# The setup of an attention and transformer kernel in a new order: one pass of statistics, tanh silu, split loads and bias waits

### Which function is being tuned?

```python
def _layernorm(x, axis=-1, eps=1e-05): ...
x = L0_attn_x
x = x + _L0_attn_ref(_layernorm(x, axis=-1), ...)
x = x + _L0_ffn_ref(_layernorm(x, axis=-1), ...)
# in _L0_attn_ref:
pos = jnp.arange(-n + 1, n)[:, None]
h = jax.nn.silu(layernorm(pos @ pb_w0 + pb_b0, pb_ln0_g, pb_ln0_b))
h = jax.nn.silu(layernorm(h @ pb_w1 + pb_b1, pb_ln1_g, pb_ln1_b))
h = h @ pb_w2 + pb_b2
bias = transpose(h[i[:, None] - i[None, :] + (n - 1)], (2, 0, 1))
xn = layernorm(x, ln_g, ln_b)
q = (xn @ Wq) * scale; k, v = split(xn @ Wkv)
sim = q @ k.T; sim = sim + bias   # null key and value in front, causal mask
out = layernorm(softmax(sim) @ v @ Wo, out_ln_g, out_ln_b)
```

### What was edited?

Both norms of x come from one set of statistics: the variance after the first norm is the variance times the square of the first scale, so VectorE computes one scale and one shift for each row, and ScalarE applies them. Silu is computed as h (1 + tanh(h/2)), with the factor of a half in the copy that follows. VectorE's order is the first MLP layer, the statistics and scales of x, the second layer. x, the identity and nine weight loads are issued by ScalarE's queue, and each engine waits for counts of its own. TensorE's and ScalarE's work on x is interleaved with the MLP. Copying NvWo moves from VectorE to ScalarE. The setup block ends without a wait for the bias quarters, and in attention VectorE waits for each quarter at the first group that reads it.

```diff
+            def go(dst, src, on):
+                sp.dma_start(dst, src).then_inc(on, 16)
+
+            pb = lambda name: a["L0_attn_pb_" + name]
+            go(rows[:, 0, :], pb("w0").to_broadcast([P, P]), mlp_ld)
+            go(pos[:, :], dr(c_pos), mlp_ld)
+            go(rows[:, 1, :], bc(pb("b0"), P), mlp_ld)
+            for n, name in enumerate(("ln0_g", "ln0_b", "b1", "ln1_g", "ln1_b")):
+                go(rows[:, 2 + n, :], bc(pb(name), P), ln_ld)
+            go(w1[:, :], pb("w1"), ld)
+            go(w2[:, :], pb("w2"), ld)
+            go(b2c[:, :], column(pb("b2")), ld)
+            go(lng[:, :], column(a["L0_attn_ln_g"]), ld)
+            go(lnb[:, :], column(a["L0_attn_ln_b"]), ld)
+            go(nbias[:, :], bc(a["L0_attn_null_attn_bias"], HEADS), ld)
+            go(og[:, :], bc(a["L0_attn_out_ln_g"], P), ld)
+            go(ob[:, :], bc(a["L0_attn_out_ln_b"], P), ld)
+            go(identb[:, :], dr(c_identb), ld)
+            go(masks[:, :, :], dr(c_masks), ld)
+            go(tab_base[:, :, :, :], dr(c_tab), ld)
             load_attn(sp, a, W, ld_w, 0, 0)
             load_ffn(sp, a, WF, ld_w, 0)
...
                 hs = HEADS // 4
                 src = bass.AP(tensor=bias_rows.tensor, offset=g * hs * (NTOK + P),
                               ap=[[1, P], [NTOK + P, hs], [1, NTOK]])
-                sp.dma_start(bias[:, g * hs:(g + 1) * hs, :], src).then_inc(bl, 16)
-            sp.wait_ge(bl, 64)
-            sp.wait_ge(ld_w, 16 * (ATTN_DMAS + FFN_DMAS))
+                sp.dma_start(bias[:, g * hs:(g + 1) * hs, :], src).then_inc(bl[g], 16)
+
+        SP_LOADS, WEIGHT_LOADS = 11, 9
 
         @block.gpsimd
         def _(pool):
+            pool.memset(warm[:, :], 0.0).then_inc(zero, 1)
             pool.memset(nk_sel[:, :, :], 0.0)
             pool.memset(nv_sel[:, :, :], 0.0).then_inc(zero, 1)
             pool.memset(padded[:, :], NEG).then_inc(zero, 1)
-            pool.wait_ge(zero, 2)
-            pool.wait_ge(ld, 16 * n_ld[0])
+            pool.wait_ge(zero, 3)
+            pool.wait_ge(w_ld, 16 * WEIGHT_LOADS)
...
+            def h_norm():
+
+                for t in range(NT):
+                    last = dve.bn_stats(stats[:, t, :], h[:, t, :])
                 step(last)
-                for t in range(n):
+                for t in range(NT):
                     last = dve.bn_aggr(mv[:, t, :], stats[:, t, :])
                 step(last)
-                step(dve.tensor_scalar(rt[:, 2, 0:n], mv[:, 0:n, 1], eps, None, ALU.add))
-                for s in rsqrt_steps(dve, rt[:, 2, 0:n], rs[:, 0:n], rt[:, 0, 0:n], rt[:, 1, 0:n]):
-                    step(s())
-                for t in range(n):
-                    last = dve.tensor_scalar(dst(t), src(t), mv[:, t, 0:1], rs[:, t:t + 1], ALU.subtract, ALU.mult)
+                step(dve.tensor_scalar(rt[:, 2, 0:NT], mv[:, 0:NT, 1], EPS, None, ALU.add))
+                for make in rsqrt_steps(dve, rt[:, 2, 0:NT], rs[:, 0:NT], rt[:, 0, 0:NT], rt[:, 1, 0:NT]):
+                    step(make())
+                for t in range(NT):
+                    last = dve.tensor_scalar(h[:, t, :], h[:, t, :], mv[:, t, 0:1], rs[:, t:t + 1],
+                                             ALU.subtract, ALU.mult)
                 step(last)
 
-            def affine(dst, g, b):
+            def h_affine(g, b):
 
                 row = lambda r: r.unsqueeze(1).broadcast_to([P, NT, P])
-                step(dve.tensor_tensor(dst, dst, row(g), ALU.mult))
-                dve.tensor_tensor(dst, dst, row(b), ALU.add).then_inc(h_ok, 1)
-
-
-
-            dve.wait_ge(mlp_ld, 16 * n_ld[1])
+                step(dve.tensor_tensor(h[:, :, :], h[:, :, :], row(g), ALU.mult))
+                dve.tensor_tensor(h[:, :, :], h[:, :, :], row(b), ALU.add).then_inc(h_ok, 1)
+
+            def twice_silu(layer):
+
+                dve.wait_ge(th, layer + 1)
+                dve.scalar_tensor_tensor(h[:, :, :], h2[:, :, :], 1.0, h[:, :, :], ALU.add, ALU.mult).then_inc(h_silu, 1)
+
+            def x_stats(tiles):
+
+                for t in tiles:
+                    last = dve.bn_stats(xst[:, t, :], x[:, t, :])
+                step(last)
+
+            def x_scales():
+
+                for t in range(TILES):
+                    last = dve.bn_aggr(xmv[:, t, :], xst[:, t, :])
+                step(last)
+                first, both, nmean, arg = (sxn[:, k, :] for k in range(4))
+                step(dve.tensor_scalar(arg, xmv[:, :, 1], EPS, None, ALU.add))
+                for make in rsqrt_steps(dve, arg, first, xt[:, 0, :], xt[:, 1, :]):
+                    step(make())
+                step(dve.tensor_tensor(arg, first, first, ALU.mult))
+                step(dve.tensor_tensor(arg, arg, xmv[:, :, 1], ALU.mult))
+                step(dve.tensor_scalar(arg, arg, EPS, None, ALU.add))
+                for make in rsqrt_steps(dve, arg, both, xt[:, 0, :], xt[:, 1, :]):
+                    step(make())
+                step(dve.tensor_tensor(both, both, first, ALU.mult))
+                dve.scalar_tensor_tensor(nmean, xmv[:, :, 0], -1.0, both, ALU.mult, ALU.mult).then_inc(xs_ok, 1)
+
+            dve.wait_ge(mlp_ld, 48)
             for t in range(NT):
                 last = dve.scalar_tensor_tensor(h[:, t, :], rows[:, 0, :], pos[:, t:t + 1], rows[:, 1, :],
                                                 ALU.mult, ALU.add)
             step(last)
-            for layer in range(2):
-                if layer:
-                    dve.wait_ge(mm, 1)
-                    row = rows[:, 4, :].unsqueeze(1).broadcast_to([P, NT, P])
-                    step(dve.tensor_tensor(h[:, :, :], banks[1][:, :].rearrange("p (t n) -> p t n", t=NT), row, ALU.add))
-                norm(lambda t: h[:, t, :], lambda t: h[:, t, :], NT)
-                affine(h[:, :, :], rows[:, 2 + 3 * layer, :], rows[:, 3 + 3 * layer, :])
-                if layer == 0:
-                    dve.wait_ge(x_ld, 16)
-                    norm(lambda t: xn[:, t, :], lambda t: x[:, t, :], TILES)
-                dve.wait_ge(ex, 1 + layer)
-                step(dve.tensor_scalar(h2[:, :, :], h2[:, :, :], 1.0, None, ALU.add))
-                step(dve.reciprocal(h2[:, :, :], h2[:, :, :]))
-                dve.tensor_tensor(h[:, :, :], h[:, :, :], h2[:, :, :], ALU.mult).then_inc(h_silu, 1)
-                if layer == 0:
-                    norm(lambda t: xn[:, t, :], lambda t: xn[:, t, :], TILES)
-                    assert step.n == XN_STEPS
-            dve.wait_ge(ld, ALL)
+            h_norm()
+            dve.wait_ge(ln_ld, 80)
+            h_affine(rows[:, 2, :], rows[:, 3, :])
+            dve.wait_ge(x_ld, 16)
+            x_stats(range(0, NT))
+            twice_silu(0)
+            x_stats(range(NT, TILES))
+            x_scales()
+            dve.wait_ge(mm, 1)
+            step(dve.tensor_tensor(h[:, :, :], banks[1][:, :].rearrange("p (t n) -> p t n", t=NT),
+                                   rows[:, 4, :].unsqueeze(1).broadcast_to([P, NT, P]), ALU.add))
+            h_norm()
+            h_affine(rows[:, 5, :], rows[:, 6, :])
+            twice_silu(1)
+            dve.wait_ge(ld, 16 * SP_LOADS)
+            dve.wait_ge(zero, 3)
             dve.wait_ge(mm, 4)
-            dve.wait_ge(zero, 2)
             dve.tensor_scalar(padded[:, P - 1:P - 1 + NTOK], banks[3][0:HEADS, :], b2c[:, 0:1], None, ALU.add).then_inc(padded_ok, 1)
-
-            step(dve.tensor_copy(NvWo[:, :], banks[5][0:HEADS, 0:P]))
             nb = nbias[:, :].unsqueeze(1).broadcast_to([P, TILES, HEADS])
             dve.wait_ge(mm, 5)
-            src = banks[6][:, 0:TILES * HEADS].rearrange("p (t n) -> p t n", t=TILES)
+            src = banks[7][:, 0:TILES * HEADS].rearrange("p (t n) -> p t n", t=TILES)
...
         @block.scalar
         def _(act):
-            act.wait_ge(ld, ALL)
+            def go(dst, src, on):
+                act.dma_start(dst, src).then_inc(on, 16)
+
+            go(x[:, :, :], a["L0_attn_x"].rearrange("b (t p) d -> p (b t) d", p=P), x_ld)
+            go(ident[:, :], dr(c_ident), id_ld)
+            go(Wq[:, :], a["L0_attn_Wq"], w_ld)
+            go(WoA[:, :, :], a["L0_attn_Wo"].rearrange("(q p) n -> p q n", p=P), w_ld)
+            for which in range(2):
+                for e in range(2):
+                    src = a["L0_attn_null_kv"][which:which + 1, :].rearrange("o (d c) -> (o d) c", c=1)
+                    go(nkv[DH * e:DH * e + DH, which:which + 1], src, w_ld)
+            go(Wk2[:, 0:DH], a["L0_attn_Wkv"][:, 0:DH], w_ld)
+            go(Wk2[:, DH:2 * DH], a["L0_attn_Wkv"][:, 0:DH], w_ld)
+            go(Wv[:, :], a["L0_attn_Wkv"][:, DH:2 * DH], w_ld)
+            act.wait_ge(zero, 1)
+            act.activation(warm[:, 1:2], warm[:, 0:1], ACT.Tanh)
+
+            def tanh_half(layer):
+
+                act.wait_ge(h_ok, 1 + layer)
+                act.activation(h2[:, :, :], h[:, :, :], ACT.Tanh, scale=0.5).then_inc(th, 1)
+
+            def copy_h(turned):
+
```

(148 more changed lines are left out.)

### What does the profiler show before the change?

How to read it: one execution, slowest core, us unless ns; L and a number is a source line. 1 busy time by engine, 2 the same in 40 slices (tenths; PEclk the granted TensorE clock), 3 DMA queues, 4 the chain that set the end, 5 groups by cost and what they waited for, 6 DMA issues and landing times. The chain is left out here.

```text
span 2223.2 us, 81907 instructions
## 1 busy us (share of the span) xinstructions
PE 2023.3 (91%) x33762; PEld 1350.3 (61%) x33762; DVE 1824.7 (82%) x4187; ACT 1404.9 (63%) x2922; POOL 1095.4 (49%) x1162
## 2 busy tenths in 40 slices
PE   2899999589999999999999999999999999999984
PEld 2556555346666666666666666666666666666662
DVE  7376777688888988888888888888888898888862
ACT  1476676155666676666766676667666676667653
POOL 0365555266555555555555555555555555555520
PEclk9799999799999999999999999999999999999997
DMA  3200000012322223222242222322223222222220
GB/s 112 77 1 1 1 1 1 1 43 72 98 74 62 62 61 113 74 68 64 61 113 71 62 57 64 111 71 69 69 60 109 67 68 64 62 72 64 65 72 24
DMA packets 116056, 136.80 MB, mean 62 GB/s; under 512 B 50388, under 2 KB 63064, under 8 KB 114920
## 3 DMA queue, kind: packets, MB, share of 16 engines
q1 hardware_dynamic: 115688, 131.58, 22.3%
HBM read 23.87 MB, written 1.09 MB: 11 GB/s over the span
## 5 line engine op out<-in xcount | busy, mean ns | idle before, releaser
L1488 POOL TENSOR_TENSOR b_qk<-b_qk,b_rn 128x512 f32<-128x512 f32 x384 | 388.3, 1042 | 552.4 <-DVE b_rn L183 552.4
L1479 POOL TENSOR_TENSOR b_qk<-b_rot 128x512 f32<-128x512 f32 x384 | 486.3, 1275 | 243.9 <-DVE b_rot L1329 243.8
L1329 DVE TENSOR_TENSOR b_rot<-bank,tab 128x1024 f32<-128x1024 f32 x384 | 462.8, 1221 | 139.8 <-ACT b_sq L1213 135.8
L991 PE MATMUL bank<-W,b_xT 128*128 128x512 f32 x768 | 410.7, 617 | 8.7 <-DVE b_rot L1329 7.2
L1213 ACT ACTIVATE b_sq<-bank 128x512 f32<-128x512 f32 x384 | 230.3, 600 | 224.5 <-PE bank L991 222.9
L1005 PEld LDWEIGHTS bank<-ident,b_qk 128*128 128x128 f32 x1536 | 186.0, 141 | 168.5 <-issue 150.7
L564 POOL TENSOR_TENSOR pr<-pr,rinv 128x128 f32<-128x128 f32 (+3 forms) x256 | 174.8, 720 | 141.9 <-DVE rinv L785 141.9
L1005 PE MATMUL bank<-ident,b_qk 128*128 128x128 f32 x1536 | 235.6, 276 | 9.1 <-POOL b_qk L1488 8.8
L1044 PE MATMUL bank<-W,b_xT 128*128 128x512 f32 x384 | 212.7, 636 | 13.0 <-DVE b_rot L1329 12.7
L1338 DVE TENSOR_REDUCE b_ssq<-b_sq 128x16 f32<-128x1024 f32 x192 | 224.2, 1209 | 0.0
L1242 ACT ACTIVATE b_v<-bank 128x512 f32<-128x512 f32 x192 | 114.7, 598 | 153.4 <-PE bank L1044 153.4
(11 more groups left out here) (151 smaller groups left out, 3435.9 us busy)
## 6 DMA issues: line engine op xcount, KB each, us to landing
b_vp<-b_v SPq DMA_DIRECT2D x576, 128.0 KB
b_vp<-b_v SPq DMA_DIRECT2D x336, 64.0 KB
W<-in_L_ffn_Wqkv SPq DMA_DIRECT2D x6, 1536.0 KB
bias<-bias_rows SPq DMA_DIRECT2D x4, 1024.0 KB, 10.1
W<-in_L_ffn_Wo SPq DMA_DIRECT2D x6, 512.0 KB
b_xs<-y SPq DMA_DIRECT2D x24, 128.0 KB
b_xs<-y SPq DMA_DIRECT2D x24, 127.0 KB
WF<-b_next_WF SPq DMA_DIRECT2D x5, 537.0 KB, 3.6
```

Of the source, the lines that this page charges most:

```text
L991: pe.matmul(PJ[j % 2][:, :], xT[:, t * P:(t + 1) * P], cols(W, i, WSZ, O_QKV + 512 * j, 512), start=True, stop=True).then_inc(qk_mm, 1)
L1329: dve.tensor_tensor(rot2[:, j % 2, :, :].rearrange("p k (h d) -> p k h d", d=DH), PJ[j % 2][:, :].rearrange("p (h d) -> p h d", d=DH).unsq ...
L1479: pool.tensor_tensor(halves(qk[:, t % 2, j, :]), halves(rot2[:, j % 2, 0, :]), halves(rot2[:, j % 2, 1, :])[:, :, ::-1, :], ALU.add).then_ ...
L1488: pool.tensor_tensor(half, half, scale, ALU.mult).then_inc(normd, 1)
```

### How long did it take before?

| | us |
|---|---|
| median of 3 runs | 2228.93 |
| lowest to highest | 2225.82 to 2229.7 |
| the profiled execution | 2225.09 |
| its span | 2223.2 |
| PE busy | 2023.3 (91%) |
| DVE busy | 1824.7 (82%) |
| ACT busy | 1404.9 (63%) |
| POOL busy | 1095.4 (49%) |

### Did it help?

The edit saved 1.1% of the run time.

The changed kernel takes 2203.12 us, the median of 4 runs (2200.99 to 2204.84), against 2228.81 us before: a ratio of 0.9887, 95% interval 0.9874 to 0.99, so 22 to 28 us less. The time lies inside the forecast range. The profiled execution took 2204.84 us with a span of 2203.1 us, 20.1 us under that of before.

What follows compares the result with a forecast made beforehand. The serial setup, 76.2 us before attention, was taken as bound by load counts, VectorE's norms and silu, and the bias-quarter wait; attention starting near 51.5, 24.7 us earlier, gave 2228.9 less 24, 2205 us, range 2197 to 2213.

Steps and rivals of the forecast that it cites:

- the loads: Start of the setup: separate counts and a second queue bring TensorE's start from 21.31 to about 14 us.
- the scales of x: Setup, VectorE after the first silu: statistics and scales of both norms take some 9.5 us, ending at 28.
- the forecast's 18.5: Setup, first MLP layer: the first silu comes at 18.5 us, after TensorE's start at about 14.
- From the second layer's affine to the store: Setup: from the affine at 35 us, tanh, silu, transposes, copy, product and bias add bring the store to 41.5.
- the forecast of TensorE's remaining work: Setup behind the store: about 9 us of values and null scores remain, so the block ends near 51.5.
- The second layer to its affine: Setup, MLP: the second layer to its affine again takes 7 us, ending at 35.
- The wait for bias quarters: Attention: quarters issued by 44.5 us land by 58, before VectorE's first read at about 60, so waiting is free.
- the way to a slower kernel that the prediction named: Setup held beyond 76 us by ScalarE's order and late weights, attention stalling on bias quarters: 2236 us; chance of slower 0.02.
- ScalarE's norming: Setup, second MLP layer: ScalarE's norming of x may delay the tanh by 1 us.
- loading the exponential's table: Attention: the block no longer leaves this table loaded, which may cost one 1.3 us load before the first exponential.
- the gain reaches the end whole: Behind the setup: nothing changes and the setup is serial, so the gain of about 24 us reaches the end.

Runs made afterwards that it cites:

- the second run: The changed kernel once more, nothing edited, beside the kernel before: 2208.54 us, ratio 0.9903.
- the first run: The changed kernel as first measured and profiled, against the kernel before: 2203.12 us, ratio 0.9887.

### Why was the prediction right in the total, and wrong in two of its terms?

**The main cause.** The kernel is 22 to 28 us faster by its first measurement, and 21.1 us (18 to 25) by a second one beside the kernel before on another occasion, because the serial setup is shorter: attention's first product starts at 56.63 us (55.84 in the second run) instead of 76.20. Attention itself keeps its length: from the first to the last read of the bias 304.1 us before, 303.9 in both runs after. At the last bias read the two runs are 21.6 and 20.5 us ahead, 19.6 and 20.4 of that at attention's start.

**Where the 20 us come from.** By stages, in the first run: TensorE's start 2.4 us, from there to the MLP's second layer 6.1, from there to the store of the bias rows 2.5, from the store to attention's start 8.6. With one part undone at a time, attention started later than in the changed kernel run beside it (55.84 us): by 8.0 us when the block waited again for all four bias quarters, by 6.3 with silu by exponential and reciprocal, by 4.9 with both norms of x on VectorE. With all loads in one queue and in the old order it started at 61.51, 4.9 to 5.7 us later than in the two runs of the changed kernel, some 1.5 of it because TensorE worked more slowly behind the store. These add to 24 to 25 us, more than the 19.6 to 20.4 that were gained, so the parts cannot be added up: what one is worth depends on the others. The wait for quarters that nobody needed yet, which take 6.1 to 12.9 us from issue to landing, shows it best. It costs 8.0 us in the changed kernel, but in the kernel before attention started only 3.3 us after the last copy of the values, so that without the wait alone some 3 us would have been gained, an estimate. Two parts were never undone alone: TensorE's and ScalarE's work on x placed between the steps of the MLP, and the separate counts of loads. The whole was 2.8 to 4.2 us slower in the first three of these runs, less than the 7.5 us between four executions of the changed kernel; the order among the parts is read from the timelines, not from the times.

**The step that was mis-sized: the loads.** The prediction had TensorE start at about 14 us, 7 us earlier, thanks to separate counts and a second queue. It started at 18.91 and 18.08, only 2.4 to 3.2 us ahead of 21.31. The last load that TensorE waits for was issued only 4.4 us sooner (13.3 for 17.7 us), since the issues of the four small null_kv loads alone took 6.31 us in ScalarE's queue (2.56 before); and it landed 5.5 us after its issue, where the last one before had taken some 3.6. With separate counts, but one queue and the old order of issue, TensorE started at 22.19: the second queue with its order was worth 3.3 to 4.1 us.

**The other mis-sized step: the scales of x.** The forecast gave VectorE 9.5 us from the first silu to both scales. It took 11.2 (22.79 to 34.00), 1.8 of them since four steps of 16 columns lay under GpSimd's table products and took 0.58 to 0.65 us instead of 0.17. With the tables built later they took 0.17 again.

**How the errors add up.** The forecast had the store leave at 41.5 us; it left at 48.29, 6.8 us later. TensorE's start gave 4.9 of that and the scales 1.7. The first silu ended 3.9 us behind TensorE's start, 0.6 less than forecast if the forecast's 18.5 is the silu's end. From the second layer's affine to the store it took 7.4 us instead of 6.5: the second silu was ready at 42.67, but TensorE was at null scores and turned h only from 43.75. At attention's start the error was 5.1 us, since the forecast of TensorE's remaining work (10 us behind the store) was too long: it was 8.3.

**Steps that held.** The second layer to its affine took 7.0 us. The wait for bias quarters cost nothing: VectorE's first read at 63.41 us was released by TensorE's scores, though the last quarter landed at about 64.4 (its issue at 51.5 plus 12.9) and not by 58 as forecast; only later heads need it. So the way to a slower kernel that the prediction named, attention standing for its bias, did not occur. ScalarE's norming held up the tanh by 0.4 us (affine done at 40.91, tanh at 41.32), where 1 was allowed for.

**A term that was not there.** The prediction charged up to 1.3 us for loading the exponential's table in attention. The changed kernel has one load in the setup, at 13.74 us for 1.28 us, off the path, and none before the first exponential at 64.20: tanh and exponential did not need a reload.
**What held only in part: the gain reaches the end whole.** It held to the last bias read. From there to the first norm of y the changed kernel took 182.5 and 182.9 us, 3 us more than the 179.4 before, and was 18.5 and 17.0 us ahead then. Some 2.2 us of this are 16 products of attention's last group, 4.53 us for 2.37, at a granted clock of 0.66 between 370 and 380 us; whether the change brings this about was not tested. From the first to the last norm of y it took 1626.0 us in one run and 1632.3 in the other, 1627.4 before. By then the two runs were 19.9 and 12.1 us ahead.

**Why the total was near all the same.** By its own terms the setup gained 5 us less than forecast at attention's start (19.6 for 24.7), yet the first measurement came out 25.7 us faster and the second 21.1. The closeness of the first median (2203.12 for 2205) to the forecast is thus partly luck; 17 to 22 us is what the timelines account for up to the layers. The rest of the first 25.7, 4 us or more, stays within the scatter of executions; that the change causes it was neither shown nor excluded.

### What carries over to other kernels?

A block that ends with a wait for a transfer charges whatever of the transfer outlasts the other engines' work, even when its first reader comes later: give each part a count of its own and let the reader wait. The shorter the rest of the block becomes, the more this is worth. Before a second queue is credited with the earlier arrival of a load, look at how long issues take and how long loads take to land when both queues are in use. In a serial stretch, undo the parts one at a time and read their worth from the timeline where the stretch ends; the parts do not add up, and medians of a kernel that is 30 times longer cannot part them.

### What did the runs show of the hardware?

- VectorE's small two-input steps (128x16) took 0.17 us alone and 0.58 to 0.69 us while GpSimd multiplied 128x256 tiles, in the two runs of the changed kernel and in the one with one queue; with GpSimd moved they took 0.17. In the second run of the changed kernel even steps with one input (L178, L179) took 0.69 and 0.65 us. In the first run the four VectorE steps ended at 31.74, 32.43, 33.11 and 33.80 us, and GpSimd's four products at 31.72, 32.40, 33.08 and 33.77. The steps thus read as waiting for the product under way, rather than as working more slowly; no run varied the length of the products to test it. The Trainium skill, "GPSIMD Engine Reference", section "Specifications", says that GpSimd shares its interfaces to the on-chip memory with VectorE and contends with instructions of two such inputs or in a two-port mode. The runs agree for the steps with two inputs; whether those with one input ran in a two-port mode no run shows. The price here was 0.4 to 0.5 us for each step that lay wholly under the products.
- TensorE's pace differed between executions of the setup. At the store, 8 value products took 1.10 us in the first run of the changed kernel (granted clock 1.00 from 47.3 to 48.4 us) and 1.97 with late tables or one queue; 16 of them take 3.65 us where the granted clock is 0.50, the lower of the two levels (1.2 GHz for 2.4). This and the null scores behind it (3.63 us for 16, against 0.96 and 1.79 for 8 each) make the 1.5 us between 8.2 and 9.7 us from store to attention. In the two runs with the slower pace the profile names a granted clock of 1.00 for this stretch, which the durations contradict, so here the durations are the better sign of the level. The same holds in the second run of the changed kernel between 40 and 46 us: 8 value products took 1.95 us at a named clock of 1.00, and 1.95 in the first run at 0.50.
- Issuing a load was not of fixed cost: the four null_kv issues took 2.56 us in the queue of the kernel before and 6.31 and 5.62 us in ScalarE's queue in the two runs of the changed kernel, with both queues active; one of the four alone took 4.02 and 3.54 us. With everything in one queue they took 2.66. Loads also took longer to land: the last weight load (Wv) 5.5 and 5.8 us, against 3.9 and 4.0 with one queue.
